# Second attention of a Perceiver block: the first head's scores are awaited and searched chunk by chunk on VectorE

### What is the reference?

```python
Q = (x_text @ Wq).reshape(Bb, Tt, H, DH)              # 256 tokens, 4 heads of 32
K = (x_vision @ Wk).reshape(Bb, Gg, H, DH)            # 4096 context rows
scores = jnp.einsum('bthd,bghd->bhtg', Q, K) / np.sqrt(DH).astype(np.float32)
scores = jnp.where(vision_mask[:, None, None, :], scores, -jnp.inf)
topv, topi = jax.lax.top_k(scores, K_TOP)             # K_TOP = 32
probs = jax.nn.softmax(topv, axis=-1)
attn = jnp.zeros_like(scores).at[bi, hi, ti, topi].set(probs)
attn_mean = attn.mean(axis=1)                         # over the heads
c_t = jnp.einsum('btg,bgd->btd', attn_mean, x_vision @ Wv)
# c_t then modulates a state-space convolution; a feed-forward layer, a gated scan and a mixture of experts follow
```

### What does the change do?

For the first head alone, VectorE no longer waits for all eight chunks ahead of its search. It waits for the first chunk, runs that chunk's eight searches, waits for the second, and so on. For the other heads the wait stands where it was, ahead of the first search. No other line changes.

```diff
@@ -1635,8 +1635,11 @@
             def find(n):
 
                 a, k8 = Asc[:, n % 3, :], m8[:, n % 2, :]
-                dve.wait_ge(S("A_copied"), CH * (n + 1))
                 for c in range(M // PART):
+                    if n == 0 and c % (512 // PART) == 0:
+                        dve.wait_ge(S("A_copied"), c * PART // 512 + 1)
+                    elif c == 0:
+                        dve.wait_ge(S("A_copied"), CH * (n + 1))
                     last = nc.vector.max(cand[:, 8 * c:8 * c + 8], a[:, PART * c:PART * (c + 1)])
                 link(last)
```

### What does the profiler show before the change?

The page is one execution under the profiler, slowest core; times in us unless marked ns, Lnnn a source line. Parts: engine busy times, 40 slices in busy tenths (PEclk is TensorE's granted clock), DMA queues, the critical chain, the costliest instruction groups (busy, mean ns, idle before and its releaser), DMA issues.

```text
span 969.8 us, 12037 instructions
## 1 busy us (share of the span) xinstructions
PE 635.1 (65%) x3994; PEld 419.0 (43%) x3994; DVE 663.5 (68%) x1417; ACT 443.7 (46%) x746; POOL 241.2 (25%) x183
## 2 busy tenths in 40 slices
PE   5766401189999998997482237755558076747998
PEld 2355301146555555554241123322235074637997
DVE  3889957876776676762278642999996954236776
ACT  2368546615555555556013014545547330235664
POOL 3055625500000000000153400003330300007996
PEclk9978755559999999999585556878769589768999
DMA  8000591050646455233710120000000009500000
GB/s 200 10 23 3 66 121 25 3 66 9 72 52 76 59 68 68 36 128 109 256 24 0 41 90 1 0 0 1 0 0 1 0 3 415 253 0 1 2 1 12
DMA packets 33866, 55.68 MB, mean 57 GB/s; under 512 B 13416, under 2 KB 28520, under 8 KB 31600
## 3 DMA queue, kind: packets, MB, share of 16 engines
q1 hardware_dynamic: 33808, 54.94, 26.6%
HBM read 38.90 MB, written 1.31 MB: 41 GB/s over the span
## 4 chain that ended last, share of the span: by engine, by line
DVE 27%; PE 12%; ACT 4%; issue 4%; POOL 3%; DVEq 0%; ACTq 0%; POOLq 0%
DVE y L1640 6%; DVE EB L1682 3%; POOL prod L1250 3%; PE PS L805 2%; DVE m L1644 2%; DVE h_part L1788 2%; DVE euc L1804 2%; DVE zT L1646 2%; ACT h_part L1017 1%; DVE hw L1805 1%; PE PS L816 1%; DVE euc L1803 1%; PE PS L695 1%; PE PS L862 1%; PE PS L902 1%
## 5 line engine op out<-in xcount | busy, mean ns | idle before, releaser
L1432 DVE TENSOR_REDUCE mxp<-PS 128x1 f32<-128x1024 f32 x128 | 150.9, 1220 | 67.0 <-PE PS L592 67.0
L1011 ACT ACTIVATE prob<-PS 128x512 f32<-128x512 f32 x256 | 139.0, 595 | 100.2 <-PE PS L600 96.7
L600 PE MATMUL PS<-qst,kst 128*128 128x256 f32 x512 | 99.5, 307 | 15.5 <-DMA qst<-rows 11.7
L600 PEld LDWEIGHTS PS<-qst,kst 128*128 128x128 f32 x512 | 77.1, 192 | 53.3 <-ACT prob L1011 28.3
L592 PE MATMUL PS<-kst,qst 128*128 128x512 f32 x256 | 94.4, 456 | 1.5 <-DVE mxp L1432 1.5
L581 PE MATMUL PS<-UV 128*16 128x16 f32 x512 | 16.2, 185 | 96.7 <-POOL UV L1221 59.9
L1640 DVE MAX8 y<-Asc 128x8 f32<-128x64 f32 x512 | 65.6, 211 | 15.5 <-ACT Asc L1073 15.2
L1267 POOL TENSOR_TENSOR AM<-AM,EB 128x4096 f32<-128x4096 f32 x4 | 35.5, 8866 | 150.5 <-ACT EB L1098 150.5
L617 PE MATMUL PS<-prob,vst 128*17 128x256 f32 x1024 | 69.1, 388 | 0.9 <-ACT prob L1011 0.9
L1237 POOL MEMSET wraw<- 64x512 f32 x1 | 0.5, 519 | 275.2 <-DVE zT L1497 275.2
L902 PE MATMUL PS<-z_part,gu_part 128*128 128x256 f32 x432 | 61.9, 295 | 5.8 <-POOL gu_part L1277 5.6
(11 more groups left out here) (340 smaller groups left out, 1324.8 us busy)
## 6 DMA issues: line engine op xcount, KB each, us to landing
kst<-k_hi SPq DMA_DIRECT2D x32, 256.0 KB, 6.5
gup<-in_gupT_dram SPq DMA_DIRECT2D x4, 2048.0 KB, 24.1
kst<-k_lo SPq DMA_DIRECT2D x16, 256.0 KB, 8.6
down<-in_downT_dram SPq DMA_DIRECT2D x4, 1024.0 KB, 26.0
ctxn<-in_ctx_dram SPq DMA_DIRECT2D x1, 3072.0 KB, 11.0
ctxT<-in_ctxT_dram SPq DMA_DIRECT2D x4, 512.0 KB, 6.2
opart<-ostage SPq DMA_DIRECT2D x128, 16.0 KB, 2.1
ctxT<-in_ctxT_dram SPq DMA_DIRECT2D x1, 2048.0 KB, 12.4
```

The source lines that it names most:

```text
L600: last = nc.tensor.matmul(bank(4 + j % 2)[:, u * T:(u + 1) * T], kst[:, h // 2 % STACKS, (2 * j + u) * P:(2 * j + u + 1) * P], qst[:, h % ...
L1011: nc.scalar.activation(prob[:, i % BUFS, :], bank(4 + i % 2), ACT.Exp, scale=HD ** -0.5)\
L1432: nc.vector.reduce_max(mxp[:, n, s:s + 1], PS[:, 2 * (s % 2):2 * (s % 2) + 2, :].rearrange("p a b -> p (a b)"), AX).then_inc(S("s_free"), 1)
```

### What were the times without the change?

| | |
|---|---|
| time, median of 3 runs | 974.68 us (972.63 to 974.9) |
| profiled execution, its own time | 971.58 us |
| its span (first to last instruction) | 969.8 us |
| mean granted TensorE clock | 0.812 of full speed |
| busy share: TensorE, VectorE, ScalarE, GpSimd | 65%, 68%, 46%, 25% |
| MAX8 of line 1640 | 512 instructions, 65.6 us busy |
| idle time of VectorE just before them | 15.5 us, of it 15.2 us until ScalarE's copy into `Asc` |

### What did the forecast say?

The chain feeding VectorE's first search was taken to bound the kernel where the change acts; 7.2 us less a few tenths, cut to 6.4 us by the count, gave 974.7 - 6.4 = 968.3 us, between 966.0 and 970.5.

### Did it help?

New time over old: 0.9943, so faster.

| | before | changed |
|---|---|---|
| time, median of 7 runs | 974.66 us (971.18 to 974.9) | 968.69 us (966.22 to 971.1) |
| ratio to before, 95% interval | | 0.9943 [0.9925, 0.9962] |
| span of the profiled execution | 969.8 us | 964.6 us |
| mean granted TensorE clock | 0.812 | 0.812 |

The kernel became 6.0 us faster by the medians, against 6.4 us forecast. The diff adds three lines, so that line 1640 is now 1643, 1670 is 1673 and so on.

The account below looks back on a forecast made before the run.

Parts of the forecast that it names:

- The search fits between two chunks: VectorE, head 0: 1.03 us of searches per chunk fit into 1.07 us between chunks; 7.2 us go, less a few tenths.
- The count waits for TensorE: TensorE's program order: head 1's scores stand before the count, which moves from 619.18 to about 612.8 us, a 6.4 us gain.
- The exponential's table load costs nothing: ScalarE: the load ends at 614.70 us, about when head 0's maximum would be ready, so it costs nothing.
- The gain carries to the end: After head 0, VectorE runs nearly without idle time and later stages hang on it, so the whole 6.4 us reach the end.
- The feared other side: Last 175 us: granted TensorE clock 0.83 instead of 0.89 would add 9.8 us, ending at 978 us; chance of slower 0.03.

### Why was the prediction right?

The main cause: VectorE used to stand idle, for 15.2 us, until all eight chunks of the first head's scores were copied, and only then searched them for 8.2 us. Now it searches each chunk while the next is made (it stands idle for 8.2 us, most of it before the first chunk), and 7.1 us of that search are off the path. The search is followed by the count: a tiny matmul on TensorE that sums how many candidates were kept, which VectorE reads before it goes on to the second head. TensorE must first finish the second head's scores before it counts, and so lets 6.5 us through. The kernel went from 974.66 to 968.69 us, ratio 0.9943 [0.9925, 0.9962]. That is a gain of 3.7 to 7.3 us, so the times bear out the direction and the rough size; the steps are borne out by the traces.

- **The search fits between two chunks.** The prediction reckoned 1.03 us for a chunk's eight searches against 1.07 us between chunks, and one chunk's search left behind the last copy. The first two chunks arrive further apart (VectorE waited 0.96 and 0.42 us), the other six were searched in 6.48 us at the pace of the copies, one each 1.07 us, and the search ended 1.14 us after the last copy. Counted from the third copy the search ended 14.20 us later before and 7.11 us later now: 7.1 us gone, where 7.2 less a few tenths was forecast. That the gain goes by this overlap was shown by a kernel with two waits, for four chunks and then all eight: half of the search stays behind the last copy, and from the third copy to the second head's search it gained 4.04 us (the kernel took 970.17 us, beside 972.82 us before).
- **The count waits for TensorE.** The prediction cut the gain to 6.4 us, since the count stands behind the second head's scores in TensorE's program. It does: VectorE was ready at 612.94 us, the last score matmul began at 613.31 us, the count at 613.62 us, and VectorE's wait for it grew from 0.35 to 0.97 us. From the third copy to the second head's search the time fell from 22.14 to 15.66 us, by 6.48 us. The Trainium skill, page "TensorE: Matmul & The Clock Gate", section "Step-by-step: what each phase is for", says of weight loads and matmuls that "The MATMULs themselves stay in program order"; the trace agrees, with the count 0.68 us behind VectorE, where it was 0.06 us before. Further matmuls put ahead of the count confirmed it from the other side: 11.3 us of them held the count until 625.50 us, where VectorE was ready at 620.77 us, and the kernel took 1.0038 [1.0012, 1.0065] of the time of before.
- **What limits now.** With the mask matmuls of the first two heads left out, so that a chunk takes TensorE 0.86 us, TensorE waited for VectorE again (1.82 us), and the distance from the third copy to the second head's search fell by another 0.91 us. With the first head's count neither awaited nor read, that distance fell by 1.06 us, and VectorE then waited 1.22 us for the second head's last copy. So after the change the making of the first two heads' scores is the limit, as the chain of work has it too: it runs through their matmuls up to the count. The count and its reading cost about 1 us beyond that. These are readings of the traces; the kernel times (966.7 and 967.17 us, beside 972.82 us before) don't tell either from the change.
- **It is not TensorE's clock.** The change also closes a pause of TensorE before the count, 6.41 us long. With 5.3 us of it filled by other matmuls and the search left as it was, TensorE ran at a granted 1.00 and the time did not move: ratio 1.0000 [0.9973, 1.0028].
- **The exponential's table load costs nothing.** ScalarE loads the table of the exponential behind the second head's last copy. The load ended at 615.62 us, 0.44 us after the maximum that it was to wait for, so the exponential began that much late; no wait of VectorE for it appears at the start of the second head, as forecast.
- **The gain carries to the end.** Of the two profiled executions the changed one reached the first copy 0.34 us later and then took 0.58 us longer from the first to the third copy, as its clock rose later, so that the second head's search began 5.56 us earlier (620.98 to 615.42). The last head's search began 5.47 us earlier (749.56 to 744.09) and the span was 5.2 us shorter. The last few tenths were not traced to an instruction, and that all 6.4 us reach the end, as forecast, is within the interval of the times but not shown to the tenth.
- **The feared other side.** The prediction saw a way to a slower kernel, 978 us, if the granted clock of the last 175 us fell from 0.89 to 0.83. That did not come: it was 0.89 in both, with TensorE busy for 135.65 us before and 135.48 us after.

### What carries over to other kernels?

Where a consumer waits for a whole tile that arrives in pieces, look at the first one in a chain: later ones are hidden behind other work (here all other heads' searches began without waiting for scores), but the first has nothing to hide behind, and its work overlaps for the price of a few waits. The gain is the work that moves ahead of the last piece, here 7/8 of 8.2 us, up to the point where the next engine's program order, or the delivery of the next tile, takes over. Read that second limit from the timeline before forecasting: here the last matmul standing ahead of the count gave 6.4 us, and the trace shows 6.48 us from the third copy to the second head's search.

### What did the runs show that was not expected?

TensorE's clock rises at different places in different executions. The float32 score matmul of a chunk, which runs in two passes, takes 2.08 us at the low level (1.2 GHz, granted clock 0.50) and 1.02 us at the high one (2.4 GHz, granted 1.00). Both stand in the trace of before:

```profile
593.21 2.08 PE L816 MATMUL PS<-k1T,wo 128*128 128x512 f32 x2 [1.58 <-ACT wout L1064]
...
597.57 1.02 PE L816 MATMUL PS<-k1T,wo 128*128 128x512 f32 x2
```

The first and third copies of the first head lay 3.03 us apart in the profile of before, 3.61 us with the change, and 2.61, 3.05, 3.69 and 3.99 us in four of the experiments, none of which changes these chunks. The Trainium skill, page "TensorE: Matmul & The Clock Gate", section "What's actually happening", says that the number of slow matmuls of one kernel varies between runs. These profiles, one of each kernel, agree, and show it in the middle of a kernel. A difference of a microsecond between two profiles' distances that contain this stretch can therefore not be put down to an edit, and the third copy was the better mark.

A float32 matmul of 128 by 512 appears as two passes that follow one another every 0.43 us at the high clock (the 1.02 us above reach from the start of the first pass to the end of the second), so that 13 of them filled 11.3 us and not half of that.
